# A pairwise interaction tower: two couples by lookup, and thirty steps with the batch on partitions

### What is the reference?

```
# ids (512, 32); tables tbl_f (1000 to 125000, 64); L0_rec_kernel (64, 496, 64); all float32
e = stack([tbl_f[ids[:, f]] for f in range(32)], axis=1)          # (512, 32, 64)
rows, cols = np.triu_indices(32, k=1)                              # 496 pairs
pij = einsum('bpe,dpe,bpd->bp', e[:, rows], kernel, e[:, cols])    # (512, 496)
z = pij @ W.T + b                                                  # (512, 256)
h = concatenate([z, dense_ctx], axis=1)                            # (512, 272)
h = maximum(h @ W_top1 + b_top1, 0)                                # (512, 512)
h = maximum(h @ W_top2 + b_top2, 0)                                # (512, 256)
y = h @ W_top3                                                     # (512, 1)
```

### Which lines change?

Four parts. (1) The two first couples of the first half (fields 0, 1, 2 and 5, each with a table of 1000 rows, by a new field order) are not gathered: the tables are loaded whole, VectorE compares the ids with the row numbers in eight wide instructions, and TensorE multiplies tables by those ones and zeros straight into the transposed form. (2) Seven blocks of the first half and eight of the second, 30 of the 128 steps, are contracted with the batch on the output's partitions: `et` is the stationary operand and 512 columns of kernel weights move. VectorE multiplies by the gathered rows as they are, and 16 ScalarE activations with an accumulator output, four to a plan step, sum 64 columns each (in the two last steps one VectorE reduction does). The sums are transposed once in each half and are a further chunk of the product with `W`. (3) Other sums by the selector come three steps behind, with ten slots. (4) The kernel weights have 8 slots in place of 16 and are loaded again for the second half; couples are transposed up to three steps ahead; the layers of the first half lie further apart.

```diff
+FIELD_ORDER = (0, 1, 2, 5, 3, 4) + tuple(range(6, FIELDS))
+LOOKED_UP = 2
+LOOKUP_ROWS = 1000
+LOOKUP_PARTS = 125
+LOOKUP_BLOCKS = LOOKUP_ROWS // LOOKUP_PARTS
...
-FIRST_CHUNKS = 4
-CHUNK_LEAD = 12
+CHUNK_SLOTS = 8
+FIRST_CHUNKS = 2
+CHUNK_LEAD = 16
+MLP_LOAD_CHUNK = 11
+ROW_BLOCKS = (((8, 1), (9, 1), (10, 1), (12, 1), (12, 2), (13, 1), (14, 1)),
+              ((6, 0), (7, 0), (8, 1), (9, 1), (10, 0), (11, 0), (12, 0), (13, 0)))
+ROW_FROM = (17, 8)
+ROW_TO = (45, 42)
+ROW_SLOTS = 6
+ROW_PARTS = 4
+DVE_ROWS = 2
...
-SUM_LAG = 2
-PROD_SLOTS = 8
+SUM_LAG = 3
+LAST_SUMS = 2
+PROD_SLOTS = 10
...
+MLP_AT = (4, 8, 10, 13, 17)
+NEAR = 8
+COUPLE_LEAD = 3
...
+                if (n, b) in ROW_BLOCKS[h]:
+                    by_rows += [("rows", n, 4 * b, at, bt) for bt in range(HBT)]
+                else:
+                    steps += [("pair", n, 4 * b + 2 * part, at + 2 * part, 0) for part in range(2)]
...
+    merged, taken = [], 0
+    for x, step in enumerate(steps):
+        merged.append(step)
+        due = taken < len(by_rows) and x >= ROW_FROM[h] + taken * (ROW_TO[h] - ROW_FROM[h]) // len(by_rows)
+        if due and by_rows[taken][1] <= step[1]:
+            merged.append(by_rows[taken])
+            taken += 1
...
+        for i in BY_ROWS[h]:
+            if by_dve(h, i):
+                due(base + i + 1, "reduce", h, i, 0)
+            else:
+                for q in range(ROW_PARTS):
+                    reduced = max(reduced, base + i) + 1
+                    due(min(reduced, HALVES * N_STEPS - 1), "reduce", h, i, q)
+        rows_due = min(max(base + BY_ROWS[h][-1] + 2, reduced) + 1, HALVES * N_STEPS - 1)
+        due(rows_due, "rows_out", h)
...
+        tbl = [emb[0:LOOKUP_PARTS, HBT + f // 2, f % 2 * LOOKUP_BLOCKS * D:(f % 2 + 1) * LOOKUP_BLOCKS * D]
+               for f in range(2 * LOOKED_UP)]
+        onehot = [prod[0:LOOKUP_PARTS, c, :, :] for c in range(LOOKUP_BLOCKS)]
+        ids_all = pij[0:LOOKUP_PARTS, HALVES - 1, 0:2 * LOOKED_UP, :].bitcast(I32)
         ps = ctx.enter_context(nc.psum_tensor("ps", [P, 8, BATCH], F32))
         ACC, TP = 6, 7
+        LOOKUP_BANK = (5, ACC)
...
+            for f in (0, 2):
+                sp.dma_start(tbl[f], tables[FIELD_ORDER[f]].rearrange("(p c) d -> p (c d)", p=LOOKUP_PARTS)
+                             ).then_inc(tables_loaded[f], 16)
...
+            for f in range(2 * LOOKED_UP):
+                sp.wait_ge(tables_loaded[f], 16)
+            for k in range(HALVES * CHUNKS):
+                if k >= FIRST_CHUNKS:
+                    sp.wait_ge(t_ready, max(chunk_steps(k)[0] - CHUNK_LEAD, 1))
+                if k >= CHUNK_SLOTS:
+                    sp.wait_ge(t_ready, chunk_steps(k - CHUNK_SLOTS)[1] + 1)
+                load_chunk(k)
+                if k == MLP_LOAD_CHUNK:
+                    for load in mlp_loads:
...
+                    pool.wait_ge(looked_up, LOOKED_UP)
+                for c in range(LOOKED_UP if h == 0 else 0, COUPLES):
...
+            act.dma_start(ids_all, ids_t.unsqueeze(0).broadcast_to([LOOKUP_PARTS, 2 * LOOKED_UP, HB])
+                          ).then_inc(lookup_ids_loaded, 16)
+            act.dma_start(row_of[:, :], row_numbers).then_inc(row_of_loaded, 16)
+            for f in (1, 3):
+                act.dma_start(tbl[f], tables[FIELD_ORDER[f]].rearrange("(p c) d -> p (c d)", p=LOOKUP_PARTS)
+                              ).then_inc(tables_loaded[f], 16)
...
+                elif kind == "reduce" and not by_dve(*item[1:3]):
+                    i, q = item[2:]
+                    slot = ROW_PRODUCTS.index((h, i)) % ROW_SLOTS
+                    act.wait_ge(prod_ready, h * N_STEPS + i + 1)
+                    for x in range(q * 16 // ROW_PARTS, (q + 1) * 16 // ROW_PARTS):
+                        pairs = row_prod[:, slot, x // 8, x % 8 * D:(x % 8 + 1) * D]
+                        row = 16 * row_place(h, i) + x
+                        last = nc.scalar.activation(
+                            pairs, pairs, ACT.Copy,
+                            accum_out=row_sums[:, h * HBT + STEPS[h][i][4], row:row + 1])
+                    if q == ROW_PARTS - 1:
+                        last.then_inc(act_reduced, 1)
...
+                if kind == "rows":
+                    r = ROW_PRODUCTS.index((h, i))
+                    if r >= ROW_SLOTS:
+                        wait_rows_taken(ROW_PRODUCTS[r - ROW_SLOTS])
+                    e = emb[:, h * HBT + bt, 2 * m * D:2 * (m + 4) * D].unsqueeze(1).broadcast_to([P, 2, 8 * D])
+                    nc.vector.tensor_tensor(row_prod[:, r % ROW_SLOTS, :, :], t, e, ALU.mult).then_inc(prod_ready, 1)
+                    return
...
+            def reduce_rows(h, i):
+                slot, at = ROW_PRODUCTS.index((h, i)) % ROW_SLOTS, 16 * row_place(h, i)
+                dve.wait_ge(prod_ready, h * N_STEPS + i + 1)
+                nc.vector.tensor_reduce(row_sums[:, h * HBT + STEPS[h][i][4], at:at + 16],
+                                        row_prod[:, slot, :, :].rearrange("p j (x d) -> p (j x) d", d=D),
+                                        AXES.X, ALU.add).then_inc(dve_reduced, 1)
...
+            for c in range(LOOKUP_BLOCKS):
+                nc.vector.tensor_scalar(onehot[c], ids_all.rearrange("p (j f) b -> p j (f b)", j=2),
+                                        row_of[:, c:c + 1], None, ALU.is_equal).then_inc(onehot_ready, 1)
...
+            def look_up(m):
+                for c in range(LOOKUP_BLOCKS):
+                    pe.wait_ge(onehot_ready, c + 1)
+                    for half in range(2):
+                        f = 2 * m + half
+                        pe.wait_ge(tables_loaded[f], 16)
+                        mm = nc.tensor.matmul(ps[half * D:(half + 1) * D, LOOKUP_BANK[m], 0:HB],
+                                              tbl[f][:, c * D:(c + 1) * D], onehot[c][:, m, half * HB:(half + 1) * HB],
+                                              start=(c == 0), stop=(c == LOOKUP_BLOCKS - 1))
+                mm.then_inc(looked_up, 1)
...
+            def transpose_rows(h):
+                pe.wait_ge(act_reduced, sum(row[0] <= h for row in ACT_ROWS))
+                if h == HALVES - 1:
+                    pe.wait_ge(dve_reduced, DVE_ROWS)
+                pe.wait_ge(tp_taken, TP_USES.index(("rows_out", h)))
+                for x, (c, rows) in enumerate(chunks_of(h)[SUM_CHUNKS - 2:-2]):
+                    for b in range(HBT):
+                        last = nc.tensor.transpose(ps[0:rows, TP, x * HB + b * P:x * HB + (b + 1) * P],
+                                                   row_sums[:, h * HBT + b, x * P:x * P + rows], ident[:, :])
+                last.then_inc(transposed, 1)
...
+                if kind == "rows":
+                    tile = slice((h * HBT + bt) * P, (h * HBT + bt + 1) * P)
                     for jj in range(2):
                         own = slice(jj * D, (jj + 1) * D)
-                        right = (m, n)[jj] if kind == "diags" else n
-                        last = nc.tensor.matmul(t[:, jj, x * HB:(x + 1) * HB],
```

More of the change, by code:

```diff
@@ L60, in half_steps @@
                 at += 2
-        steps += [("singles", 4 * a + 3, 4 * a, at), ("diags", 4 * a + 3, 4 * a, at + 2)]
+        steps += [("singles", 4 * a + 3, 4 * a, at, 0), ("diags", 4 * a + 3, 4 * a, at + 2, 0)]
         at += 4
[L63 to L70, removed]
-def make_plan():
[L75 to L79, removed]
+    merged, taken = [], 0
@@ new lines, in half_steps @@
+    for x, step in enumerate(steps):
[4 more added lines that the diff above has]
+            taken += 1
+    assert taken == len(by_rows)
+    return merged
+STEPS = [half_steps(h) for h in range(HALVES)]
+N_STEPS = len(STEPS[0])
+SUMMED = [[i for i, s in enumerate(steps) if s[0] != "rows"] for steps in STEPS]
@@ new lines, with chunks_of, row_place @@
+BY_ROWS = [[i for i, s in enumerate(steps) if s[0] == "rows"] for steps in STEPS]
+FILLS = 2
+SUM_CHUNKS = 2 * FILLS
+ROWS = [16 * len(blocks) for blocks in ROW_BLOCKS]
+ROW_CHUNKS = max(-(-rows // P) for rows in ROWS)
+W_CHUNKS = SUM_CHUNKS + ROW_CHUNKS
+def chunks_of(h):
+    rows = [(SUM_CHUNKS + c, min(P, ROWS[h] - c * P)) for c in range(-(-ROWS[h] // P))]
+    return [(c, P) for c in range(SUM_CHUNKS - 2)] + rows + [(c, P) for c in range(SUM_CHUNKS - 2, SUM_CHUNKS)]
+def row_place(h, i):
+    return ROW_BLOCKS[h].index((STEPS[h][i][1], STEPS[h][i][2] // 4))
@@ new lines, in by_dve, with first_steps, fill_end @@
+def by_dve(h, i):
+    return h == HALVES - 1 and BY_ROWS[h].index(i) >= len(BY_ROWS[h]) - DVE_ROWS
+def first_steps(h):
+    first = {}
+    for i, (kind, n, m, at, bt) in enumerate(STEPS[h]):
+        for c in (n,) if kind in ("pair", "rows") and n >= 4 else (m, m + 1, n) if kind == "pair" else range(n + 1):
+            first.setdefault(c, i)
+    return [min(first[x] for x in range(c, COUPLES)) for c in range(COUPLES)]
+def fill_end(h, start, end):
+    return end == len(SUMMED[h]) or end % FILL_STEPS == 0
@@ L83, in due @@
```

(157 more changed lines are left out.)

109 lines of the change are left out of this document (69 added, 40 removed).

### Where does the old version spend its time?

One profiled execution on the slowest core, in us unless ns is written; L12 is line 12 of the kernel. 1 busy time (PEld: TensorE's weight loads), 2 busy tenths in 40 slices (PEclk: granted clock), 3 DMA queues, 4 the chain that ended last, 5 costly groups with the idle time before them and its releaser, 6 DMA issues.

```text
span 249.8 us, 4139 instructions
## 1 busy us (share of the span) xinstructions
PE 224.9 (90%) x1732; PEld 140.1 (56%) x1732; DVE 153.3 (61%) x138; ACT 23.1 (9%) x53; POOL 122.2 (49%) x134
## 2 busy tenths in 40 slices
PE   6112969999999999999899999999999999999896
PEld 6001725555556656656348675666566555556484
DVE  0000555777787777878954333777887877877320
ACT  2000100000001000020121302000001000000021
POOL 5777777777777777777777777710000000000000
PEclk9655688999999999999999999999999999999999
DMA  6411133333333333851111111100000000000000
GB/s 224 159 26 26 42 98 111 110 113 111 113 110 112 113 110 113 300 173 29 21 29 26 26 29 26 26 13 0 3 1 3 0 3 0 0 3 0 3 0 0
DMA packets 8371, 15.02 MB, mean 60 GB/s; under 512 B 2977, under 2 KB 3617, under 8 KB 8354
## 3 DMA queue, kind: packets, MB, share of 16 engines
q1 hardware_dynamic: 4258, 10.56, 12.3%
q0 software_dynamic: 4096, 4.20, 8.5%
HBM read 14.75 MB, written 0.00 MB: 59 GB/s over the span
## 4 chain that ended last, share of the span: by engine, by line
PE 84%; POOL 9%; issue 3%; DMA 2%; ACT 1%
PE ps L430 46%; PE ps L445 24%; POOL emb L297 9%; PE ps L413 4%; PE ps L457 3%; PE ps L493 3%; PE ps L501 3%; DMA emb<-in_tbl,ids_sb 1%; DMA ids_sb<-in_ids 1%; PE ps L509 1%; PE ps L490 1%; ACT et L309 0%; ACT pij L313 0%; ACT emb L333 0%; ACT y_sb L337 0%
## 5 line engine op out<-in xcount | busy, mean ns | idle before, releaser
L353 DVE TENSOR_TENSOR prod<-ps,et 128x1024 f32<-128x1024 f32 x128 | 149.1, 1218 | 81.5 <-PE ps L430 81.4
L297 POOL DMA_INDIRECT emb<-in_tbl,ids_sb x128 | 121.5, 949 | 40.1 <-issue 38.7
L430 PE MATMUL ps<-et,kw 64*128 64x256 f32 x1024 | 125.1, 390 | 0.0
L430 PEld LDWEIGHTS ps<-et,kw 64*128 64x128 f32 x1024 | 96.3, 190 | 31.9 <-issue 21.6
L445 PE MATMUL ps<-prod,sel 128*32 128x512 f32 x512 | 63.5, 611 | 0.0
L413 PE MATMUL ps<-ident,emb 128*128 128x128 f32 x64 | 14.8, 315 | 20.3 <-DMA emb<-in_tbl,ids_sb 18.6
L445 PEld LDWEIGHTS ps<-prod,sel 128*32 128x32 f32 x512 | 13.8, 110 | 30.1 <-issue 22.0
L413 PEld LDWEIGHTS ps<-ident,emb 128*128 128x128 f32 x64 | 6.9, 148 | 36.3 <-issue 20.0
L309 ACT ACTIVATE et<-ps 128x256 f32<-128x256 f32 x32 | 12.3, 384 | 154.2 <-PE ps L413 154.2
L457 PE MATMUL ps<-pij,w_sb 128*128 128x256 f32 x32 | 7.7, 388 | 0.8 <-ACT pij L313 0.8
L493 PE MATMUL ps<-emb,w_sb 128*128 128x256 f32 x32 | 8.2, 382 | 0.0
(11 more groups left out here) (21 smaller groups left out, 13.9 us busy)
## 6 DMA issues: line engine op xcount, KB each, us to landing
kw<-in_k_chunks SPq DMA_DIRECT2D x16, 512.0 KB, 3.5
emb<-in_tbl,ids_sb POOLq DMA_INDIRECT x128, 2.4
w_sb<-in_w SPq DMA_DIRECT2D x2, 512.0 KB
w_sb<-in_w_t SPq DMA_DIRECT2D x1, 512.0 KB
w1d_raw<-in_w_dense SPq DMA_DIRECT2D x1, 256.0 KB
dense_raw<-in_dense_t SPq DMA_DIRECT2D x1, 256.0 KB
ids_sb<-in_ids SPq DMA_DIRECT2D x1, 64.0 KB, 1.8
bp_sb<-in_b_pair SPq DMA_DIRECT2D x1, 1.0 KB
```

The costliest lines, as they stand in the source:

```text
L297: pool.indirect_dma_start(emb[:, bt, f * D:(f + 1) * D], None, tables[f], bass.IndirectOffsetOnAxis(ids_sb[:, f, bt:bt + 1].bitcast(U32), ...
L353: nc.vector.tensor_tensor(prod[:, s % PROD_SLOTS, :, :].rearrange("p j (g b) -> p j g b", b=HB), t.rearrange("p j (g b) -> p j g b", b=HB) ...
L430: last = nc.tensor.matmul(t[:, jj, x * HB:(x + 1) * HB], kw[own, (at + x) * P:(at + x + 1) * P], et[own, right, cols(h)], start=True, stop ...
```

### How fast was the old version?

| | us |
|---|---|
| median of three runs | 251.47 |
| the profiled execution, its time / its span | 251.59 / 249.8 |
| TensorE busy | 224.9 (90%) |
| VectorE busy | 153.3 (61%) |
| GpSimd busy | 122.2 (49%) |
| ScalarE busy | 23.1 (9%) |
| chain that ended last | PE 84%, POOL 9%, issue 3%, DMA 2%, ACT 1% |

### What happened to the run time?

Change in run time: -3.3%.

The kernel after takes 243.63 us (242.65 to 243.75), the kernel before beside it 251.86 us: ratio 0.967, 95% interval 0.964 to 0.971, faster by 8.2 us. The profiled execution took 242.65 us, with a span of 240.7 us.

A forecast was written before the change was run, and what follows sets the result against it. Bounds: GpSimd's gathers until 34.1 us, then TensorE's contractions and selector sums, then a tail of small matmuls. 251.5 - 9 - 14.9 + 2 + 3 = 232.6, less about 1 for fewer weight loads: 231.5 us, range 224 to 244.

The forecast's parts named there:

- Start, forecast 9 us: Kernel start: eight gathers fewer let couple 5 land 10.0 us earlier; lookup done by about 15 us; 9 us counted.
- Selector sums, forecast 14.9 us: Middle, on TensorE's path: 30 of 128 steps lose their selector sums, 0.50 us each, saving 14.9 us.
- Stalls, forecast 2 us: Middle: VectorE's 3.65 us against TensorE's 3.93 per three steps, TensorE still leading by little; 2 us of new stalls allowed.
- Fewer weight loads, forecast 1 us gained: Spread steps: fewer weight loads were to take about 1 us off the summed time, 232.6 to 231.5 us.
- More chunks and transposes, forecast 3 us: Both halves: one more chunk in each z product (0.96 us) and transposes of row sums, together about 3 us added.
- ScalarE as the strongest way to slower: Accumulator costs as much as the sum, 448 at 0.45 us; ScalarE's queue sets the end, about 262 us; slower overall 0.09.

### Why was the forecast right in direction and wrong in size?

Forecast were 231.5 us, a gain of 20 us; measured was a gain of 8.2 us, to 243.63 us. Main cause of the measured gain: 30 of the 128 steps (the spread steps, with the batch on the output's partitions) no longer need their selector sums. With these steps put back alone the kernel took 250.68 us, so they carry 7.1 us of it. With the lookup alone taken out it took 248.05 us, so the lookup is worth 4.4 us. A good half of that only makes good what other parts of the change cost at the start: without the lookup the kernel stood 2.6 us behind the old one when VectorE began the 17th step. Main cause of the shortfall: the start, where 9 us were forecast and 2.6 came. By the spans of the profiled executions (249.8 and 240.7 us) the gain was 9.1 us, 10.9 short of the forecast: 6.4 at the start, 2.1 more of stalls, 1.0 less of sums, 1.3 from fewer weight loads, 0.5 the other way from chunks and transposes, and 0.7 that the rest of the kernel takes longer even without spread steps (195.6 against 194.9 us from step 17 on), whose cause is open. The sum is 11.0. The stated range of 224 to 244 us holds the time by 0.4 us; since the forecast priced no late lookup, that is luck.

- **Start, forecast 9 us: this step failed.** The reasoning was that eight gathers fewer put couple 5 (fields 10 and 11, asked for ahead of the sixth step in the old kernel) in 10 us earlier, and that the lookup must be ready by about 15 us. The lookup's own path, loads, compares and matmuls, was named as a condition and never summed. The tables landed at 14.0 us, the lookup ended at 22.8 us, and the first contraction stood at 24.3 us against 24.8 before. The first five steps and their transposes, which had run in the shadow of the gathers, were now on the path behind it. At step 17 the lead was 2.6 us.
- **The lookup is only the first of three limits in a row.** With the same bytes loaded as 120 and 5 partitions in place of 125, the lookup ended 4.4 us earlier, but the kernel took 242.57 us: couple 5's gather landed after 5.90 us beside a burst of weight loads. With that burst spread out too it took 245.00 us. TensorE's in-order queue asked for couple 9 four steps before use, and couple 9's last gather took 5.50 us to land, beside three weight loads that the spreading had put together. TensorE waited 3.6 us and went on at half clock. With those transposes moved back as well it took 240.83 us, 2.8 us less than the changed kernel. Keeping the weight loads apart instead was not tried. The spacing of the gathers, 1.25 us, was in the forecast for couple 5 and not carried on to couple 9.
- **Selector sums, forecast 14.9 us: right within 1 us.** With and without the spread steps they differ by 13.9 us of TensorE's path.
- **Stalls, forecast 2 us: too small.** Ordinary contractions among spread steps took 4.1 us longer than their count gives. With VectorE's multiply halved in those steps alone, the kernel took 240.91 us, 2.7 less, with ScalarE's work unchanged. The forecast compared averages, 3.65 us of VectorE against 3.93 of TensorE; but sums come in lumps, and between lumps a step of 0.94 us of TensorE meets a multiply of 1.22 us with three pairs of banks. That the multiply holds TensorE up is shown; that the lumps are why is argued from these durations. The rest of the 4.1 us was not isolated. One piece shows in the trace: VectorE's own row reduction (1.21 us, from 208.6 us) stands ahead of a multiply that ends at 210.9 us, and TensorE idles 1.1 us until then.
- **Fewer weight loads, forecast 1 us gained: none came.** No row stood behind this term. A spread contraction took 0.953 us, an ordinary one 0.944, so the 30 cost 0.3 us.
- **More chunks and transposes, forecast 3 us: 2.5 us.** Close: 1.7 us in the products with W and 0.8 in the transposes.
- **ScalarE as the strongest way to slower: did not happen.** The read of the accumulator (189 ns) does exist beside the sum (243 ns), but the pair repeats every 239 ns, since the two overlap; 448 of them are 107 us, beneath the 0.34 us apiece up to which the forecast, by its own estimate, kept ScalarE off the path.

The Trainium skill, page "DMA: Bandwidth & Descriptors", section "Why a DMA increments its semaphore by 16 and not by 1", states that a load is spread over the largest number of engines up to 16 that divides the slowest dimension of both its sides. By that rule, an estimate, it is 5 for 125 partitions and 15 for 120. The traces agree: the DMA engines' busy share stood at 0.2 to 0.4 from 1.5 to 6.5 us with 125 partitions (5 of 16 is 0.31), and at 0.7 or more from 2.5 to 9 us when the loads were split.

What stays open: that the changed kernel without its lookup is 2.6 us behind the old one at step 17 is read from waits and not isolated. Between 44 and 64 us it waits 2.8 us for gathers, 1.9 of it for couple 9, whose transposes it has ahead of step 16 where the old kernel has them ahead of step 19. It is the third of the limits above, and it was in the change from the beginning.

### What carries over to other kernels?

When a chain of transfers at the start is shortened, write down the next two things that would be waited for, with their times, and price what replaces the chain to its last matmul; the gain is the distance to the next limit, not the length of what was removed. Take in-order queues into account: an operation queued early for comfort turns into a wait once the work ahead of it becomes faster. Compare engines over the stretch between two lumps of work, not over their mean, when few buffers lie between them.

### What was not expected of the hardware?

- The same 1.5 MB of tables and ids, as 125 partitions and as 120 + 5, differed in the last table awaited by 4.1 us (13.97 and 9.84 us).
- With weight loads beside it a gather lands after 5.90 and 5.50 us and not after 2.39, while its issue stays near 0.95 us.
- A wait can cost more than it lasts. With the table loads split, TensorE waited 2.1 us for couple 5 and came back at a granted clock of 0.50, the lower of its two levels (1.2 GHz): a step took 2.08 in place of 1.08 us and the sums 3.57 in place of 1.85, 2.7 us more. In the kernel before, behind a wait of 2.1 us for the same couple, the first sums took 3.40 in place of 1.85 us. Not every wait does this: in the kernel without lookup the granted clock stayed at 1.00 behind 1.9 us of waiting for couple 9. With the weight loads paced, tables that landed earlier made the kernel slower (245.00 against 242.79 us), since the wait for couple 9 and the low clock behind it came with them.
- ScalarE's sum of 64 columns (243 ns) and the read of its accumulator (189 ns) overlap, and the pair repeats every 239 ns.
